# Five PSUM banks divided anew between scores and maximum chunks, and one causal addition for a bank

## What was changed

`MX` gets three banks and `ES` two. A chunk takes bank `c % 3` within its quad of 38 chunks and waits for the reduction of the last chunk that used its bank; the first chunk of a quad, in bank 0, follows one in bank 1. A score group waits for the exponential two groups before it, where it was three. In a diagonal chunk the matmuls of all heads come first, then one addition with as many times 128 columns as the bank has heads; only the first matmul of such a bank has `start` set.

```diff
+MX_BANKS = 3
+MX_BANK = [c % MX_BANKS for c in range(NCH)]
+def last_in_bank(c):
+    return max(n for n in range(-NCH, c) if MX_BANK[n % NCH] == MX_BANK[c])
...
-        ES = pb("ES", [P, 3, HALF])
+        ES = pb("ES", [P, 2, HALF])
         OB = pb("OB", [P, HALF])
-        MX = pb("MX", [P, 2, HALF])
+        MX = pb("MX", [P, MX_BANKS, HALF])
...
-                    if not (isinstance(b, int) and GROUPS_B * b + g < 3):
-                        pe.wait_ge(s_exp, GROUPS_B * b + (g - 2))
+                    if not (isinstance(b, int) and GROUPS_B * b + g < 2):
+                        pe.wait_ge(s_exp, GROUPS_B * b + (g - 1))
                     for x in range(nh):
-                        mm = nc.tensor.matmul(ES[:, g % 3, w * x:w * x + w], KS[0:AROWS, q, h0 + x, P * j:P * j + P],
+                        mm = nc.tensor.matmul(ES[:, g % 2, w * x:w * x + w], KS[0:AROWS, q, h0 + x, P * j:P * j + P],
...
-                if not (isinstance(b, int) and b == 0 and q == 0 and c < 2):
-                    pe.wait_ge(s_mxd, QUADS * NCH * b + (NCH * q + c - 1))
+                free = NCH * q + last_in_bank(c) + 1
+                if not (isinstance(b, int) and QUADS * NCH * b + free <= 0):
+                    pe.wait_ge(s_mxd, QUADS * NCH * b + free)
                 diagonal = s0 + w == (i + 1) * P
                 for x in range(nh):
-                    mm = nc.tensor.matmul(MX[:, c % 2, w * x:w * x + w], QS[0:SROWS, q, h0 + x, P * i:P * i + P],
-                                          KS[0:SROWS, q, h0 + x, s0:s0 + w], start=True, stop=not diagonal)
-                    if diagonal:
-                        mm = nc.tensor.matmul(MX[:, c % 2, w * (x + 1) - P:w * (x + 1)], ident16[:, :], causal[:, :],
-                                              start=False, stop=True)
+                    mm = nc.tensor.matmul(MX[:, MX_BANK[c], w * x:w * x + w], QS[0:SROWS, q, h0 + x, P * i:P * i + P],
+                                          KS[0:SROWS, q, h0 + x, s0:s0 + w], start=(not diagonal or x == 0), stop=not diagonal)
+                if diagonal:
+                    own = MX[:, MX_BANK[c], 0:nh * w].rearrange("p (a b) -> p a b", b=w)[:, :, w - P:w]
+                    mm = nc.tensor.matmul(own, ident16[:, :], causal[:, :].unsqueeze(1).broadcast_to([P, nh, P]),
+                                          start=False, stop=True)
```

More of the change, by code:

```diff
@@ L770, in exps @@
                     act.wait_ge(s_es, GROUPS_B * b + g + 1)
-                    src = ES[:, g % 3, 0:nh * w].rearrange("p (a b) -> p a b", b=w)
+                    src = ES[:, g % 2, 0:nh * w].rearrange("p (a b) -> p a b", b=w)
                     nc.scalar.activation(PR[:, n % 3, h0:h0 + nh, 0:w], src, ACT.Exp).then_inc(s_exp, 1)
@@ L1065, in chunk @@
                 nc.vector.tensor_reduce(mx[:, h0:h0 + nh, i, s0 // HALF],
-                                        MX[:, c % 2, 0:nh * w].rearrange("p (a b) -> p a b", b=w), AX, ALU.max)\
+                                        MX[:, MX_BANK[c], 0:nh * w].rearrange("p (a b) -> p a b", b=w), AX, ALU.max)\
                     .then_inc(s_mxd, 1)
```

## What the kernel has to compute

```python
scores = jnp.einsum('bhtd,bhsd->bhts', q, k) * scale
scores = jnp.where(causal, -jnp.inf, scores)
attn = jax.nn.softmax(scores, axis=-1)
seq_out = jnp.einsum('bhts,bhsd->bhtd', attn, v)
```

## The kernel as it stood

| quantity | value |
|---|---|
| time, median of three runs | 4370.88 us (4367.06 to 4371.99) |
| profiled execution, its own time / its span | 4376.43 / 4374.7 us |
| TensorE, VectorE, ScalarE, GpSimd busy, share of the span | 81%, 66%, 44%, 44% |
| TensorE busy in 450:1450, 1450:2450, 2450:3650 us | 907.76, 902.62, 1093.21 us |
| VectorE busy in the same stretches | 694.92, 710.54, 847.19 us |
| granted TensorE clock in the same stretches | 0.96, 0.96, 0.96 |

### One profiled run, no edit

One profiled execution on the slowest core, in us unless ns is written; L12 is line 12 of the kernel. 1 busy time (PEld: TensorE's weight loads), 2 busy tenths in 40 slices (PEclk: granted clock), 3 DMA queues, 4 the chain that ended last, 5 costly groups with the idle time before them and its releaser, 6 DMA issues. The chain is left out here.

```text
span 4374.7 us, 75816 instructions
## 1 busy us (share of the span) xinstructions
PE 3552.3 (81%) x20578; PEld 1801.5 (41%) x20578; DVE 2874.6 (66%) x5580; ACT 1911.4 (44%) x3907; POOL 1932.9 (44%) x2024
## 2 busy tenths in 40 slices
PE   4689989899989898998989898989898987314555
PEld 2244444444444444444444444444444443103343
DVE  2567677776767676767676767676767674486443
ACT  2064546454545454555555555545454544001111
POOL 5144535444444445353536262626262621006776
PEclk8699999999999999999999999999999998557667
DMA  3415252626152525252535352535252521203333
GB/s 78 62 42 107 72 105 67 110 64 110 59 112 51 117 59 116 61 107 69 105 72 102 74 102 74 102 74 100 70 107 62 112 69 37 79 24 100 114 109 89
DMA packets 262616, 365.91 MB, mean 84 GB/s; under 512 B 93627, under 2 KB 195627, under 8 KB 249808
## 3 DMA queue, kind: packets, MB, share of 16 engines
q1 hardware_dynamic: 245840, 321.95, 34.4%
q0 software_dynamic: 16384, 39.09, 3.1%
HBM read 219.04 MB, written 151.58 MB: 85 GB/s over the span
## 5 line engine op out<-in xcount | busy, mean ns | idle before, releaser
L1065 DVE TENSOR_REDUCE mx<-MX 128x1 f32<-128x512 f32 (+3 forms) x2432 | 1529.7, 656 | 619.9 <-PE MX L639 382.2
L772 ACT ACTIVATE PR<-ES 128x512 f32<-128x512 f32 (+2 forms) x2688 | 1336.5, 539 | 1192.2 <-PE ES L605 1184.6
L636 PE MATMUL MX<-KS,QS 96*128 96x512 bf16 (+3 forms) x3072 | 980.8, 344 | 214.3 <-DVE mx L1065 208.5
L605 PE MATMUL ES<-QS,KS 99*128 99x512 bf16 (+3 forms) x3072 | 963.1, 340 | 76.3 <-issue 59.1
L888 POOL TENSOR_SCALAR_AFFINE_SELECT PR<-PR 128x512 f32<-128x512 f32 x512 | 343.6, 671 | 1352.7 <-ACT PR L772 1349.3
L623 PE MATMUL OB<-PR,VS 128*32 128x512 f32 (+3 forms) x6144 | 703.5, 531 | 36.4 <-POOL PR L888 36.3
L636 PEld LDWEIGHTS MX<-KS,QS 96*128 96x128 bf16 x3072 | 303.2, 100 | 820.9 <-DVE mx L1065 579.9
L605 PEld LDWEIGHTS ES<-QS,KS 99*128 99x128 bf16 x3072 | 294.0, 100 | 332.2 <-issue 134.5
L639 PE MATMUL MX<-causal,ident 128*128 128x128 bf16 x2048 | 411.2, 226 | 0.0
L1395 ACT ACTIVATE gotT<-TP 128x256 f32<-128x256 f32 x128 | 49.1, 383 | 571.4 <-PE TP L1366 568.7
L623 PEld LDWEIGHTS OB<-PR,VS 128*32 128x32 f32 x6144 | 166.8, 147 | 271.1 <-issue 208.8
(11 more groups left out here) (150 smaller groups left out, 4787.4 us busy)
## 6 DMA issues: line engine op xcount, KB each, us to landing
parts_d<-parts SPq DMA_DIRECT2D x64, 768.0 KB, 5.1
QS<-parts_d SPq DMA_DIRECT2D x384, 128.0 KB, 7.7
KS<-parts_d SPq DMA_DIRECT2D x384, 128.0 KB, 8.4
vmem<-vrow SPq DMA_DIRECT2D x128, 256.0 KB, 2.1
xh<-in_x SPq DMA_DIRECT2D x16, 1024.0 KB, 6.9
VS<-vmem SPq DMA_DIRECT2D x64, 256.0 KB, 3.3
xr<-in_x SPq DMA_DIRECT2D x32, 512.0 KB, 4.1
gh<-vmem SPq DMA_DIRECT2D x32, 512.0 KB, 5.1
```

The source lines that it names most:

```text
L605: mm = nc.tensor.matmul(ES[:, g % 3, w * x:w * x + w], KS[0:AROWS, q, h0 + x, P * j:P * j + P], QS[0:AROWS, q, h0 + x, t0:t0 + w], start=T ...
L636: mm = nc.tensor.matmul(MX[:, c % 2, w * x:w * x + w], QS[0:SROWS, q, h0 + x, P * i:P * i + P], KS[0:SROWS, q, h0 + x, s0:s0 + w], start=T ...
L772: nc.scalar.activation(PR[:, n % 3, h0:h0 + nh, 0:w], src, ACT.Exp).then_inc(s_exp, 1)
L1065: nc.vector.tensor_reduce(mx[:, h0:h0 + nh, i, s0 // HALF], MX[:, c % 2, 0:nh * w].rearrange("p (a b) -> p a b", b=w), AX, ALU.max)\
```

## On the chip

The edit saved 2.3% of the run time.

The changed kernel takes 4268.13 us, the median of 4 runs (4262.53 to 4275.4). The kernel before, on the same chip, takes 4369.78 us. The ratio is 0.9769, with a 95% interval of 0.9751 to 0.9786: 102 us or 2.3% faster.

The account below looks back on a forecast made before the run. TensorE was taken to bound the loop, held up in bursts by VectorE's reductions. 4371 - 110 (chunk bank) + 45 (score bank) - 5 (additions) = 4301 us, rounded to 4305 us for what ScalarE may hide; range 4235 to 4385.

Parts of the forecast that it names:

- What bounds the loop: Loop over the batches: TensorE sets the pace, busy 2903.6 of 3200 us, waiting most for VectorE's chunk reductions, 177.8 us, in bursts.
- The gain of the chunk bank: Chunk matmuls in the loop: a third bank lets TensorE run one reduction further ahead, saving 110 us over the whole loop.
- The price of the score bank: Score groups: with two banks, later groups of units without other TensorE work between wait for exponentials, costing 45 us.
- The additions: Diagonal chunks: one merged causal addition streams as many columns as four separate ones, so it saves only 5 us.
- The strongest way to the other side: Score matmuls: ScalarE returns banks late; exponential waits of 54.2 us growing by 160 give 4415 us; chance of slower overall 0.21.

## Afterwards

### Why the forecast had the direction and missed the size

**The main cause** is the third bank for chunks. With three chunk banks, two score banks and the additions as before, the kernel took 4271.9 us; with two and two, 4383.31 us: the third chunk bank alone is worth 111 us. Taking the third score bank away cost about 7 us (4383.31 against 4373.73 us before; ratio 1.0016, interval 0.9998 to 1.0033), and merging the additions brought nothing (4374.23 us, ratio 1.0001).

**What bounds the loop: right.** The forecast had TensorE setting the pace, held up in bursts by VectorE's reductions. Its wait for them fell from 208.5 to 131.2 us, while a reduction stayed at 0.68 us.

**The gain of the chunk bank, put at 110 us: the amount met by luck.** The forecast took all 110 us from shorter waits for reductions, 100 of them from the 177.8 us between 450 and 3650 us. There the wait fell by 73 us, and over the whole span by 77 us. Between two and three chunk banks, all else equal, it fell by 69 us, and 13 us came back as a new wait of TensorE for another result of VectorE. The rest of the 111 us was left out of the forecast: a stop at the start of a batch shorter by 12.5 us (60.8 to 48.3 us in total), and 51 us less busy time of TensorE with the same instructions (3554.8 to 3503.9 us). Its clock at the start of a batch, told below, may account for a part of that; the rest is open.

**TensorE's clock: the missing term.** In the kernel before, the granted clock fell from the upper of its two levels (2.4 GHz) to the lower (1.2 GHz) at two places in most batches. One place is a 2.3 us wait for GpSimd, which puts the causal zeros into a diagonal block of exponentials: in 11 of 12 batches the 22 us behind it ran at a mean of 0.84 to 0.92, and value matmuls of 0.88 us took 1.52 us. Filling that wait with useless matmuls in the kernel before made it 24 us faster (4349.31 us, ratio 0.994) with the clock at 1.00. The same fill in the changed kernel brought nothing (4269.45 us), since behind this wait the clock is at 1.00 without it. So some 24 us of the time before hung on the clock at this place, and the changed kernel no longer loses them there. They are not part of the 111 us: the clock missing in the 22 us behind the wait was 2.2 us a batch before and 0.2 us already with two and two banks, so it went with the score bank, as a side effect that the forecast did not have. The Trainium skill, "TensorE: Matmul & The Clock Gate", section "What's actually happening", says "the default state is throttled, and activity releases the throttle"; the fill of the kernel before agrees with it. The other place is the start of a batch, where the clock that was missing fell from 6.3 to 3.9 us a batch (6.8 us with two and two banks, 4.7 with three chunk banks); there it was read from the rows and not isolated.

**The price of the score bank, put at 45 us: the step that failed.** The wait for exponentials did rise by 38 us after the change, 32 us with two and two banks, near the forecast. What failed is taking this wait as lost time. With two and two banks the waits for reductions and for GpSimd's mask fell by 14 and 12 us, and TensorE's idle time in all stayed as it was (822.4 us before, 824.4 with two and two). The net price was about 7 us. The clock that stayed up behind the wait for the mask may have paid for some of it: with all 24 us of the fill counted, the price would be an estimated 31 us without it, still less than the 45. That was not isolated. In the sum, 110 - 45 + 5 = 70 us, this is the term that was mis-sized: with 7 us in its place, and nothing for the additions, the sum is 103 us, and 102 were measured. As the 110 us in it came out for other reasons than forecast, so close a fit is luck.

**The additions, put at 5 us: nothing.** The reason given, that one addition of 512 columns streams as much as four of 128, holds: a four-head chunk takes 0.46 us instead of 0.48 (60 ns a matmul before, where the forecast read 58). The same page of the Trainium skill, section "Wait — 56ns, not 53.3ns?", gives 55.6 ns for a matmul of 128 columns and 215.7 ns for 512, so four small ones cost an estimated 7 ns more than a large one. The trace has 0.02 us, more than that and still nothing in the kernel's time.

**The strongest way to the other side: misread.** The forecast feared that ScalarE returns its score banks late: scores waited 54.2 us for exponentials, and 160 us more would make 4415 us. But the 54.2 us add up two things, 11.3 us of idle time ahead of the score matmuls and 43.0 us ahead of their weight loads. In the same stretch, 450 to 3650 us, the changed kernel has, in us and times:

```profile
  ACT PR L785: 207.0, 448
```

So that row did grow by 153 us, and the kernel became 102 us faster all the same. Only 47.4 of the 207.0 us are ahead of the matmuls; the rest is idle time of the weight loads, which run beside the matmuls.

### What to carry to other kernels

When a fixed number of PSUM banks is divided between two producers on one TensorE queue, give the bank to the side whose waits are long and bunched, as here the 208.5 us for reductions against 13.7 us for exponentials, and price the bank taken away by a run or by what stands behind it in the queue: a wait that only moves ahead of another costs little. Read the granted clock in short stretches behind each long wait, as a busy column hides the time that a clock of 0.85 costs; a clock that falls ahead of a wait that another engine ends may cost little, as the wait then shrinks (here from 1.95 us to 0.33 to 0.45). Before a wait is taken from a row, see whether it counts matmuls or weight loads. Filling one wait with work that is thrown away is a cheap test of what the clock is worth there.

### What the runs showed of the hardware

In the kernel before, TensorE's clock fell to half around the end of a wait of 2.30 us, behind shorter ones, in 11 of 12 batches. In the kernels with two score banks (two chunk banks, three, and three with the merged additions) the same wait was 1.93 to 1.95 us in 21 of 36 batches, and in 20 of these the clock behind it stayed at full; in the other 15 it had fallen ahead of the wait, and 0.33 to 0.45 us of the wait were left. The clock missing in the 22 us behind the wait was 2.2 us a batch before and under 0.1 us after, on the mean of 12 batches. That the length of this one wait decides it was not isolated: the stretch ahead of it had changed too, with 1.18 us of idle time in the last 10 us before the change and 1.76 us after. Only that work in place of the wait keeps the clock up was.
